# A graph layer whose degree-dependent bias is formed in fp32 on GpSimd and added by VectorE

**Profiler page.** How to read it: one execution, slowest core, us unless ns; L and a number is a source line. 1 busy time by engine, 2 the same in 40 slices (tenths; PEclk the granted TensorE clock), 3 DMA queues, 4 the chain that set the end, 5 groups by cost and what they waited for, 6 DMA issues and landing times.

```text
span 285.4 us, 4952 instructions
## 1 busy us (share of the span) xinstructions
PE 274.8 (96%) x1378; PEld 238.7 (84%) x1378; DVE 207.1 (73%) x694; ACT 142.6 (50%) x297; POOL 0.2 (0%) x4
## 2 busy tenths in 40 slices
PE   7899999999999999999999999999999999999980
PEld 5768898888889888988988898898889889888960
DVE  2869777877777786877778777777868777787774
ACT  3443555546445554644555464455546445554542
POOL 0000000000000000000000000000000000000000
PEclk9999999999999999999999999999999999999996
DMA  6934030615425061432606143250624326030306
GB/s 197 358 100 149 1 110 1 194 66 149 110 84 173 0 189 68 147 110 83 174 0 195 62 147 110 88 169 0 180 77 147 110 86 172 0 110 3 110 1 224
DMA packets 27030, 31.81 MB, mean 111 GB/s; under 512 B 1030, under 2 KB 26891, under 8 KB 27019
## 3 DMA queue, kind: packets, MB, share of 16 engines
q1 hardware_dynamic: 27018, 31.67, 35.8%
HBM read 19.09 MB, written 12.58 MB: 111 GB/s over the span
## 4 chain that ended last, share of the span: by engine, by line
PE 93%; DVE 2%; DMA 2%; SPq 1%; issue 1%; ACT 0%; ACTq 0%
PE bank L374 74%; PE bank L418 8%; PE bank L387 5%; PE bank L389 4%; DMA w_self<-WselfT 2%; PE bank L411 1%; DVE stats L793 0%; SPq L297 0%; PE bank L453 0%; PE bank L455 0%; ACT y_out L533 0%; DVE t_sum L785 0%; PE bank L454 0%; ACT self_hi L521 0%; DVE odd_scratch L763 0%
## 5 line engine op out<-in xcount | busy, mean ns | idle before, releaser
L515 ACT CAST x_hi<-x_in 128x384 fp32r<-128x384 f32 x64 | 32.8, 512 | 108.2 <-PE bank L418 106.5
L785 DVE SCALAR_TENSOR_TENSOR t_sum<-bank,inv_deg,s_sb 128x384 f32<-128x384 f32 x64 | 39.5, 617 | 52.2 <-PE bank L389 49.9
L374 PE MATMUL bank<-nb_hi,x_hi 128*128 128x384 f32 x192 | 51.0, 373 | 0.0
L533 ACT ACTIVATE y_out<-t_sum,shift,rstd 128x384 f32<-128x384 f32 x63 | 44.4, 710 | 5.3 <-DVE shift L827 3.4
L374 PE MATMUL bank<-self_hi,x_hi 128*128 128x384 f32 x192 | 44.5, 338 | 1.1 <-ACT self_hi L521 1.1
L374 PE MATMUL bank<-self_lo,x_hi 128*128 128x384 f32 x192 | 44.1, 337 | 0.0
L374 PE MATMUL bank<-nb_lo,x_hi 128*128 128x384 f32 x192 | 43.9, 337 | 0.0
L374 PE MATMUL bank<-self_hi,x_lo 128*128 128x384 f32 x192 | 43.7, 336 | 0.0
L374 PE MATMUL bank<-nb_hi,x_lo 128*128 128x384 f32 x192 | 43.7, 336 | 0.0
L691 DVE TENSOR_TENSOR x_lo<-x_in,x_hi 128x384 fp32r<-128x384 f32 x64 | 35.5, 555 | 9.9 <-ACT x_hi L515 9.5
L374 PEld LDWEIGHTS bank<-nb_hi,x_hi 128*128 128x128 f32 x192 | 30.7, 188 | 12.1 <-issue 11.7
(11 more groups left out here) (62 smaller groups left out, 193.5 us busy)
## 6 DMA issues: line engine op xcount, KB each, us to landing
x_in<-x_t SPq DMA_DIRECT2D x15, 768.0 KB, 4.5
out<-y_out SPq DMA_DIRECT2D x15, 768.0 KB, 3.9
adj_in<-adj SPq DMA_DIRECT2D x16, 256.0 KB, 4.3
out<-y_out SPq DMA_DIRECT2D x4, 192.0 KB, 2.7
w_self<-WselfT SPq DMA_DIRECT2D x3, 192.0 KB, 3.7
w_adj<-WadjT SPq DMA_DIRECT2D x3, 192.0 KB, 4.0
w_rev<-WrevT SPq DMA_DIRECT2D x3, 192.0 KB, 4.8
rel<-rel_weights SPq DMA_DIRECT2D x1, 424.0 KB
```

The lines of the kernel that those rows point to most:

```text
L374: last = nc.tensor.matmul(bank[:, 0:H], lhs[slot][:, c * N:(c + 1) * N], rhs[:, c, :], start=(n == 0 and c == 0), stop=(closed and n == le ...
L515: nc.scalar.copy(x_hi[of.slot][:, :], x_in[of.gslot][:, of.j, :]).then_inc(x_hi_done, 1)
L533: nc.scalar.activation(y_out[done.gslot][:, done.j, :], t_sum[done.gslot][:, done.j, :], ACT.Identity, bias=shift[done.gslot][:, done.j:do ...
L785: nc.vector.scalar_tensor_tensor(out=t_sum[of.gslot][:, of.j, :], in0=ps_c[of.slot][:, 0:H], scalar=inv_deg[of.gslot][:, of.j:of.j + 1], i ...
```

**Timings so far.**

- time, median of 3 runs: 287.38 us
- span of the profiled execution: 285.4 us
- granted TensorE clock, mean of the span: 0.991
- TensorE busy, matmuls / weight loads: 274.8 us (96%) / 238.7 us (84%)
- VectorE busy: 207.1 us (73%)
- ScalarE busy: 142.6 us (50%)
- GpSimd busy: 0.2 us
- TensorE in each 40 us from 20 to 260 us: busy 40.00, clock 1.00
- bias product (line 418), 64x384, x64: 27.6 us, mean 433 ns
- degree product (line 411), 128x512, x16: 6.3 us, mean 392 ns
- factors (line 750), VectorE, x16: 12.6 us, mean 788 ns

**Task.**

```python
adj = heads.astype(hs.dtype)
radj = jnp.swapaxes(adj, 1, 2)
deg = adj.sum(-1)
rdeg = radj.sum(-1)
deg_c = jnp.where(deg > 0, deg, 1.0)
rdeg_c = jnp.where(rdeg > 0, rdeg, 1.0)
ctx = jnp.matmul(adj, hs @ Wadj.T + badj) / deg_c[..., None]
ctx = ctx + jnp.matmul(radj, hs @ Wrev.T + brev) / rdeg_c[..., None]
ctx = ctx + hs @ Wself.T + bself
agg = jnp.einsum('bij,bijr->bir', adj, E[rels])
rel = agg @ Wr.T + br * deg[..., None]
rr = jnp.where(rr > NUM_BASE, rr, 0)      # rr = rels transposed + NUM_BASE
ragg = jnp.einsum('bij,bijr->bir', radj, E[rr])
rel = rel + ragg @ Wrr.T + brr * rdeg[..., None]
x = _layernorm(x + ctx + rel, axis=-1)
```

**Patch.** The bias leaves TensorE. Once, behind the first graphs, four fp32 matmuls with a broadcast left side give `per_degree` and `constant` on all 128 partitions, and ScalarE copies them to SBUF. For each graph GpSimd then computes `scaled = per_degree * deg` and `bias_term = scaled + constant`, and VectorE adds `bias_term` as it reads `ps_s` into `s_sb`, which ScalarE's copy did before. The bias product of each graph, the degree product of each group and the factors made from it are gone. x_lo, a subtraction of two SBUF operands, moves from VectorE to GpSimd. The clamp of the degrees at 1 gives way to a test for empty rows, which sends such an adjacency to the general path.

```diff
@@ tensor engine @@
-                products(ps_s[of.slot], of.slot, self_hi, self_lo, before, False)
-
-            def degree_rows(of):
-
-                wait(pe, cast_done, of.group())
-                wait(pe, factors_done, of.group(-1))
-                nc.tensor.matmul(ps_deg[:, :], ones_r[:, :], a_r[of.gslot][:, :, :],
-                                 start=True, stop=True).then_inc(deg_row_done, 1)
-
-            def bias_product(of):
-
-                if of.j == 0:
-                    wait(pe, factors_done, of.group())
-                nc.tensor.matmul(ps_s[of.slot][:, 0:H], factors[of.gslot][:, of.j, :], bias_rhs[:, :],
-                                 start=False, stop=True).then_inc(s_done, 1)
+                products(ps_s[of.slot], of.slot, self_hi, self_lo, before).then_inc(s_done, 1)
+
+            def bias_rows_of_all():
+
+                pe.wait_ge(rel_in, 32)
+                for n, (row, w) in enumerate(((1, R_WR), (NUM_BASE + 1, R_WRR))):
+                    nc.tensor.matmul(ps_per_deg[:, 0:H], rel[:, R_E + row:R_E + row + 1].to_broadcast([R, P]),
+                                     rel[:, w:w + H], start=(n == 0), stop=False)
+                nc.tensor.matmul(ps_per_deg[:, 0:H], tab[0:5, C_SEL:C_SEL + 1].to_broadcast([5, P]), biases[:, :],
+                                 start=False, stop=True)
+                nc.tensor.matmul(ps_const[:, 0:H], tab[0:5, C_SEL + 1:C_SEL + 2].to_broadcast([5, P]), biases[:, :],
+                                 start=True, stop=True).then_inc(bias_summed, 1)
...
@@ scalar engine @@
-            def copy_s(of):
-
-                wait(act, s_done, of.graphs())
-                wait(act, t_done, of.graphs(-2))
-                nc.scalar.copy(s_sb[of.slot][:, :], ps_s[of.slot][:, 0:H]).then_inc(s_copied, 1)
...
@@ GpSimd, new @@
+            def low_part_of_x(of):
+
+                wait(pool, x_hi_done, of.graphs())
+                wait(pool, *x_parts_free(of))
+                nc.gpsimd.tensor_tensor(x_lo[of.slot][:, :], x_in[of.gslot][:, of.j, :], x_hi[of.slot][:, :].bitcast(fp32),
+                                        ALU.subtract).then_inc(x_lo_done, 1)
+
+            def bias_inputs(of):
+
+                if of.is_graph(0):
+                    wait(pool, bias_ready, 2)
+                wait(pool, deg_done, of.group())
+                wait(pool, bias_term_done, of.graphs(-1))
+
+            def bias_of(of):
+
+                nc.gpsimd.tensor_scalar(scaled[:, :], per_degree[:, :], deg[of.gslot][:, of.j:of.j + 1], 0.0,
+                                        ALU.mult, ALU.add).then_inc(scaled_done, 1)
+                wait(pool, scaled_done, of.graphs())
+                wait(pool, s_biased, of.graphs(-2))
+                nc.gpsimd.tensor_tensor(bias_term[of.slot][:, :], scaled[:, :], constant[:, :],
+                                        ALU.add).then_inc(bias_term_done, 1)
+
+            def step(at):
+                if at.exists() and not (at.is_graph(0) or at.is_graph(1)):
+                    bias_inputs(at)
+                if (at + 1).exists():
+                    low_part_of_x(at + 1)
...
+                if at.exists() and not at.is_graph(0):
+                    bias_of(at)
@@ vector engine @@
-            def low_part_of_x(of):
...
-            def degree_factors(of):
+            def inverse_degrees(of):
...
+                wait(dve, lowest_done, of.group(-1))
+                nc.vector.tensor_tensor(lowest_deg[:, :], lowest_deg[:, :], deg[s][:, :],
+                                        ALU.min).then_inc(lowest_done, 1)
...
+            def bias_added(of):
+
+                wait(dve, s_done, of.graphs())
+                wait(dve, bias_term_done, of.graphs())
+                wait(dve, t_done, of.graphs(-2))
+                nc.vector.tensor_tensor(s_sb[of.slot][:, :], ps_s[of.slot][:, 0:H], bias_term[of.slot][:, :],
+                                        ALU.add).then_inc(s_biased, 1)
...
                 old = at + -1
+                if old.exists() and not at.is_graph(1):
+                    bias_added(old)
                 if at.j == 0 and at.exists() and not at.is_graph(0):
-                    degree_factors(at)
-                if (at + 1).exists() and not at.is_graph(0):
-                    low_part_of_x(at + 1)
+                    inverse_degrees(at)
```

More of the change, by code:

```diff
@@ L45 @@
 WARM = 10
-KB = 64
-LOW = 32
 C_ID = 0
 C_SEL = C_ID + P
-C_LIM = C_SEL + KB
-C_END = C_LIM + 2
+C_END = C_SEL + 2
 R_E, R_WR, R_WRR, R_END = 0, NUM_REL, NUM_REL + H, NUM_REL + 2 * H
@@ L65, in constants @@
     t[:, C_ID:C_ID + P] = np.eye(P)
[L66 to L75, removed]
+    t[[B_R, B_RR], C_SEL] = 1.0
+    t[[B_ADJ, B_REV, B_SELF], C_SEL + 1] = 1.0
     return t, np.tile(np.arange(NUM_REL, dtype=np.float32), (P, 1))
@@ L104, in graph_layer @@
         rel = sb("rel", [R, R_END])
-        e_sel = sb("e_sel", [R, 2, KB])
         biases = sb("biases", [5, H])
-        bias_all = sb("bias_all", [KB, H], fp32r)
-        bias_rhs = sb("bias_rhs", [KB, H], fp32r)
+        per_degree = sb("per_degree", [P, H])
+        constant = sb("constant", [P, H])
         x_in = [sb(f"x_in{s}", [P, G, HC * N]) for s in range(2)]
@@ L115, in graph_layer @@
         y_out = [sb(f"y_out{s}", [P, G, H]) for s in range(2)]
-        factors = [sb(f"factors{s}", [KB, G, N], fp32r) for s in range(2)]
         deg = [sb(f"deg{s}", [P, G]) for s in range(2)]
@@ L131, in graph_layer @@
         z_lo = [sb(f"z_lo{s}", [P, H], fp32r) for s in range(2)]
+        scaled = sb("scaled", [P, H])
+        bias_term = [sb(f"bias_term{s}", [P, H]) for s in range(2)]
         s_sb = [sb(f"s_sb{s}", [P, H]) for s in range(2)]
@@ L135, in graph_layer @@
         odd_sum = sb("odd_sum", [P, G])
+        lowest_deg = sb("lowest_deg", [P, G])
+        odd_or_empty = sb("odd_or_empty", [P, G])
         odd_total = sb("odd_total", [P, 1])
@@ L162, in graph_layer @@
         banks = [ctx.enter_context(nc.psum_tensor(f"bank{i}", [P, 512], fp32)) for i in range(8)]
-        ps_deg = banks[0]
+        ps_const, ps_per_deg = banks[0:2]
+        ps_flag = banks[0]
         ps_z = banks[2:4]
@@ L183, in graph_layer @@
         consts_ready = sem("consts_ready")
-        e_sel_zero = sem("e_sel_zero")
-        e_sel_ready = sem("e_sel_ready")
         bias_summed = sem("bias_summed")
-        bias_hi_done = sem("bias_hi_done")
         bias_ready = sem("bias_ready")
+        scaled_done = sem("scaled_done")
+        bias_term_done = sem("bias_term_done")
         x_hi_done = sem("x_hi_done")
@@ L196, in graph_layer @@
         s_done = sem("s_done")
-        s_copied = sem("s_copied")
+        s_biased = sem("s_biased")
         t_done = sem("t_done")
@@ L203, in graph_layer @@
         odd_summed = sem("odd_summed")
-        deg_row_done = sem("deg_row_done")
-        factors_done = sem("factors_done")
         deg_done = sem("deg_done")
-        deg_max_done = sem("deg_max_done")
+        lowest_done = sem("lowest_done")
+        empty_added = sem("empty_added")
         inv_deg_done = sem("inv_deg_done")
@@ L366, in warm_up, with products @@
                                      ones_r[:, :].unsqueeze(1).to_broadcast([P, G, P]), start=True, stop=True)
-            def products(bank, slot, w_hi, w_lo, before, closed):
+            def products(bank, slot, w_hi, w_lo, before):
                 terms = [(x_hi, w_hi), (x_lo, w_hi), (x_hi, w_lo)]
@@ L375, in products @@
                                                 start=(n == 0 and c == 0),
-                                                stop=(closed and n == len(terms) - 1 and c == HC - 1))
+                                                stop=(n == len(terms) - 1 and c == HC - 1))
                 return last
@@ L383, in neighbour_product @@
                 wait(pe, odd_done, of.graphs(-2))
+                if of.j == 0:
+                    wait(pe, cast_done, of.group())
                 if of.is_graph(0):
@@ L394, in own_products @@
                 wait(pe, x_hi_done, of.graphs())
-                wait(pe, s_copied, of.graphs(-2))
+                wait(pe, s_biased, of.graphs(-2))
                 def before(term, c):
@@ L436, in before @@
                         wait(pe, x_lo_done, at.graphs())
[L438 to L445, removed]
+                products(ps_z[at.slot], at.slot, nb_hi, nb_lo, before).then_inc(z_done, 1)
                 if (at + -1).exists():
@@ L448, in step @@
                 if at.is_graph(1):
[L450 to L458, removed]
+                    bias_rows_of_all()
                 if not at.is_graph(0) and not at.is_graph(1):
                     own_products(at)
-                    bias_product(at)
             pe.wait_ge(consts_ready, 1)
@@ L469, in _ @@
             pe.wait_ge(verdict_ready, 1)
-            nc.tensor.matmul(ps_deg[0:1, 0:1], verdict[:, 0:1], ones[:, 0:1],
+            nc.tensor.matmul(ps_flag[0:1, 0:1], verdict[:, 0:1], ones[:, 0:1],
```

(63 more changed lines are left out.)

**Forecast.** TensorE was taken as the limit: 0.46, 0.11 and 0.06 us saved make 0.63 us a graph, 38 us over some 61 steady graphs, so 287.4 becomes 249; 3 us for late group steps gives 252 us, range 246 to 268.

**Outcome.** Run time went down by 6.8%.

The changed kernel takes 267.68 us (267.44 to 268.57, 4 runs) against 287.47 us before in the same runs: a ratio of 0.9323, 95% interval 0.9305 to 0.9342. That is 19.8 us less, where 35 us less was forecast; the time stands just inside the upper end of the range, 268.

What follows compares the result with a forecast made beforehand.

Steps and rivals of the forecast that it cites:

- TensorE sets the time before, and loses 0.63 us a graph: Steady stretch: TensorE busy without a gap at 4.10 us a graph; dropping the bias and degree products leaves about 3.5 us.
- The strongest way to slower: Three GpSimd passes become the loop's limit: at 1.5 us each, 4.5 us a graph, about 312 us; slower given 0.06.
- The guess of 3.3 us: GpSimd's three 128x384 passes per graph, each at twice VectorE's 555 ns, would take 3.3 us in all and just fit.
- VectorE near 3.0 us of work: VectorE per graph: x_lo and the factors go, a 617 ns add comes, leaving near 3.0 us of work in 3.5.
- 3 us added for late group steps: Allowance on the total time for group steps in which VectorE or GpSimd comes late: 3 us.

**Why the gain was little more than half of the forecast.**

**The main cause.** The kernel became 19.8 us faster where 35 us were forecast, because GpSimd's passes hold up small VectorE operations that read two tensors from SBUF. Six operations of 128x4 per group, 130 to 163 ns each when nothing holds them up, took 434 to 763 ns on average in the changed kernel, each until the GpSimd pass that it met was over: 57 us in place of 16. VectorE then delivered z_lo late once in each group of four graphs, so that a group took 15.22 us on average in place of 14.11, which over some 15 groups is 17 us. With one operand of these operations moved to PSUM, at the price of two more small operations a group, the matmuls no longer waited for z_lo, a group took 14.20 us and the kernel 251.9 us in place of 267.7. The Trainium skill states the rule (SBUF — State Buffer, "Who interferes with whom"): a VectorE instruction with two SBUF inputs contends with a GpSimd instruction that reads SBUF, and the second to come waits for the whole instruction. This case's traces agree, in both directions: an operation of 0.16 us took up to 1.02, and a GpSimd pass of 1.02 us took up to 1.33 when VectorE's x_lo had begun before it. That pass grew by 0.31 us, somewhat less than the 0.45 us that x_lo still had to run.

**What held: TensorE sets the time before, and loses 0.63 us a graph.** The prediction read 0.46 us for the 64-row bias product with its gap, 0.11 us for the slower products behind it and 0.06 us for the degree product. With these left out and nothing in their place the kernel took 247.6 us against 287.2, that is 39.6 us less where 38 were forecast, and a graph took 3.53 us. The Trainium skill states that switching the array's tiling mode drains it (TensorEngine Tiling (Array Packing), "Key Properties"), which may be the reason for the gap at the 64-row product. The traces show the gap and the slow start behind that product, and that both are gone without it; no run isolates the reason.

**What held: GpSimd is not the limit.** The strongest way to slower was three GpSimd passes at 1.5 us each. They measured 1.015, 0.588 and 1.017 us, 2.6 us in a graph of 3.53, and GpSimd waited 76 us for x_hi. The guess of 3.3 us was on the safe side. The fault lay in asking only whether GpSimd's own work would fit, and not what its passes would do to another engine.

**What failed: "VectorE near 3.0 us of work", and 3 us added for late group steps.** The prediction gave VectorE about 3.0 us of work in a graph of 3.5, and with it a step of slack before TensorE needs its results. The list of the work was right: the large operations kept their durations, and with one operand of the small ones in PSUM VectorE was busy 120.7 of the 140 us from 40 to 180 us, an estimated 3.06 us a graph at 3.55 us each, two added small operations a group included. In the changed kernel it was busy 129.1 of these 140 us, an estimated 3.51 us a graph at 3.81 us each, where TensorE by itself needs 3.53. So nearly all of the slack was used up, and about half of the added time (an estimated 1.3 of 2.6 us a group) fell in the step just ahead of the late z_lo. The addition for late group steps, 3 us, should have been about 17. A share of busy time alone doesn't show this: with x_lo back on VectorE it was busy just as much of that stretch (129.9 of 140 us), but at 3.53 us a graph that is 3.27 us of work, and TensorE never waited there. The durations were taken from a kernel in which GpSimd was idle (0.2 us busy), and such rows can't hold what a busy GpSimd does to them.

**Where the 20 us are.** The span of the changed kernel is 20.3 us longer than that of the kernel without bias (266.0 and 245.7). The start has 2.2 us of it: the third graph's product with z_lo begins at 25.28 in place of 23.07 us, 1.3 us of it in a wait for the first biased sum, which waits for the bias rows, ScalarE's copies and two GpSimd passes. From there to the last such product it is 17.0 us (230.6 in place of 213.6), nearly all of it in the late group steps. The end has 1.1 us (10.1 us from the last z_lo product to the end in place of 9.1).

**What stays open.** With one operand in PSUM the kernel takes 251.9 us against 247.6 without bias. By the two profiled executions, whose spans differ by 4.7 us, 1.9 us of it lie before the third z_lo product, 1.5 in the loop (14.20 us a group in place of 14.11) and 1.3 behind it. With x_lo back on VectorE (251.5 us) the groups take 14.11 us, as without bias, so there the bias costs TensorE nothing in the loop: the 4 us lie at the start (3.2) and the end (0.9). How much of this could be had by a different start was not tried, and why the loop with the operands in PSUM is 0.09 us a group slower was not looked into. In the kernel with x_lo back on VectorE a second buffer for the scaled row, and a wait for the next degrees put ahead of the second pass, were part of the edit; their share in moving GpSimd's passes away from the small operations wasn't separated from that of x_lo itself.

**What to carry to other kernels.**

When work moves to an idle GpSimd, list the VectorE instructions with two tensor inputs in SBUF that may run beside it: each can last until the GpSimd pass that it meets is over, so the small and dependent ones suffer most (0.16 us became 1.0). Keep one of their inputs in PSUM, or place them where GpSimd is waiting. In this kernel either brought it to about 4 us above the one without bias (251.9 and 251.5 against 247.6). Operations that read one tensor from PSUM and one from SBUF ran at full pace under every pass. Durations from a trace in which one engine is idle are a lower bound for a kernel in which it works.

**What the runs showed of the hardware.**

- A GpSimd pass over 128x384 fp32 took 1.015 to 1.02 us with two tensor inputs and 0.588 us with one, against 0.555 us for the two-input subtraction on VectorE. The Trainium skill's rule of thumb for elementwise work with two inputs, about twice VectorE's time (GPSIMD Engine Reference, "Engine selection"), agrees: 1.83 times.
- A VectorE `tensor_scalar` of 128x4 fp32 from SBUF to SBUF, with a single tensor input, was also held up. In the kernel with one operand of the small operations in PSUM it took 648 ns on average, at 130.75 us 0.85 us until the x_lo pass was over, while the one from PSUM to PSUM at 134.86 us took 0.17 us in the middle of such a pass. The Trainium skill counts `tensor_scalar` among the operations that can take VectorE's two-port modes and so contend with GpSimd (SBUF — State Buffer, "Who interferes with whom"); the trace agrees for the one in SBUF. The reciprocals, from SBUF to SBUF too, took 0.15 to 0.18 us, also where they began during such a pass.
- What GpSimd's passes cost depends on what they fall beside. All three cost the changed kernel some 16 us through the small operations (267.7 against 251.9 us). In the kernel before, with x_lo alone on GpSimd, one operation of each group grew to a median of 1.01 us, and the time didn't change (ratio 1.0004).
